# One key tile of each half added to the next by a DMA that GpSimd issues, and row sums of two tiles a step later

## What was changed

Tiles 6 and 7 of a half are no longer both summed by TensorE. When the weighted product of tile 7 is done, and after GpSimd's five adds of the half, GpSimd issues a DMA that adds the slot of tile 6 to the slot of tile 7 in place. TensorE waits for it and sums tile 7's slot and `acc_p`: in step 11 (first half) and in step 3 of the next unit (second half). ScalarE writes over tile 6's slot only when the DMA has ended. The last unit sums as before, in step 10, with other PSUM banks.

```diff
--- before.py
+++ after.py
@@ -476,10 +476,11 @@
 LOAD_AFTER = 2
 
 
-BY_PE, BY_PE_LAST = (6, 7), (3, 5, 6, 7)
-BY_POOL, BY_POOL_LAST = (tuple(kt for kt in range(KT) if kt not in d) for d in (BY_PE, BY_PE_LAST))
+BY_DMA, BY_PE_LAST = (6, 7), (3, 5, 6, 7)
+BY_POOL, BY_POOL_LAST = (tuple(kt for kt in range(KT) if kt not in d) for d in (BY_DMA, BY_PE_LAST))
 LAST = UNITS - 1
-SUM0, SUM1 = 10, 2
+SUM0, SUM0_LAST, SUM1 = 11, 10, 3
+assert SUM1 < BY_DMA[0]
 EARLY = 12
 SUSES = ESTEPS * HG + 2
 assert SUSES % SBANKS == 0
@@ -498,12 +499,12 @@
 
 
     first = isinstance(u, int) and u == 0
-    return SUSES * u + HG * s + h + (1 if first or (s, h) > (SUM1 + 1, 1) else 0) + (1 if (s, h) > (SUM0 + 1, 3 if is_last(u) else 1) else 0)
+    return SUSES * u + HG * s + h + (1 if first or (s, h) > (SUM1 + 1, 1) else 0) + (1 if (s, h) > ((SUM0_LAST + 1, 3) if is_last(u) else (SUM0 + 1, 1)) else 0)
 
 
 def sum_use(u, h):
 
-    return SUSES * u + HG * (SUM0 + 1) + (5 if is_last(u) else 3) if h == 0 else SUSES * (u + 1) + (0 if is_last(u) else HG * (SUM1 + 1) + 2)
+    return SUSES * u + (HG * (SUM0_LAST + 1) + 5 if is_last(u) else HG * (SUM0 + 1) + 3) if h == 0 else SUSES * (u + 1) + (0 if is_last(u) else HG * (SUM1 + 1) + 2)
 
 
 def is_last(u):
@@ -765,8 +766,8 @@
         hT_lo = placed("slot1", "f_hT_lo", [Q, P], F32R)
         last_den_c = placed("slot1", "f_den_c", [RC])
         last_rec_c = placed("slot1", "f_rec_c", [RC])
-        py = [pe_s[:, 0], pe_s[:, 2]]
-        pf = [pe_s[:, 1], po[:, :]]
+        py = [pe_s[:, 0], pe_s[:, 1]]
+        pf = [pe_s[:, 2], po[:, :]]
 
         ones_set = sem("a_ones_set")
         s_done = sem("a_s_done")
@@ -774,6 +775,8 @@
         pv_done = sem("a_pv_done")
         padd_done = sem("a_padd_done")
         tile_summed = sem("a_tile_summed")
+        acc_ready = sem("a_acc_ready")
+        acc_ended = sem("a_acc_ended")
         po_taken = sem("a_po_taken")
         o_out, den_out, rec_out = ffn.o_out, ffn.den_out, ffn.rec_out
         den_in = sem("a_den_in")
@@ -808,7 +811,7 @@
             return pe_s[:, score_use(0 if isinstance(u, int) and u == 0 else 1, s, h) % SBANKS]
 
         def sum_bank(u, h):
-            return pe_s[:, h if is_last(u) else sum_use(1, h) % SBANKS]
+            return pe_s[:, h + 1 if is_last(u) else sum_use(1, h) % SBANKS]
 
         def maxima_tiles(u, s):
 
@@ -890,6 +893,14 @@
 
         @block.gpsimd
         def _(pool):
+            def end_acc(u, r, h):
+
+                pool.wait_ge(pv_done, ESTEPS * u + KT * h + BY_DMA[1] + 1)
+                pool.sem_inc(acc_ready, 1)
+                pool.dma_start(probs[:, (ESTEPS * r + KT * h + BY_DMA[1]) % SLOTS],
+                               probs[:, (ESTEPS * r + KT * h + BY_DMA[0]) % SLOTS],
+                               accum_op=ALU.add).then_inc(acc_ended, DMA)
+
             def unit(u, r, turn):
 
                 by_pool = BY_POOL_LAST if is_last(u) else BY_POOL
@@ -906,6 +917,8 @@
                             before = acc_p[:, h]
                         nc.gpsimd.tensor_tensor(acc_p[:, h], before, probs[:, (ESTEPS * r + s) % SLOTS],
                                                 ALU.add).then_inc(padd_done, 1)
+                    if not is_last(u):
+                        end_acc(u, r, h)
 
             units(pool, unit)
             tiles.gpsimd_program(pool)
@@ -921,7 +934,9 @@
                 if exists(old_u):
                     if is_last(old_u) and old_kt in BY_PE_LAST:
                         act.wait_ge(tile_summed, summed_last(old_h, old_kt))
-                    elif not is_last(old_u) and old_kt in BY_PE:
+                    elif not is_last(old_u) and old_kt == BY_DMA[0]:
+                        act.wait_ge(acc_ended, DMA * (2 * old_u + old_h + 1))
+                    elif not is_last(old_u) and old_kt == BY_DMA[1]:
                         act.wait_ge(s_done, sum_use(old_u, old_h))
                     else:
                         act.wait_ge(padd_done, added(old_u, old_h, old_kt))
@@ -954,7 +969,7 @@
                             outputs(u, 0)
                         if h == 1 and s == SUM1 + 1 and exists(u - 1):
                             sums(u - 1, 1)
-                        if h == (3 if is_last(u) else 1) and s == SUM0 + 1:
+                        if (s, h) == ((SUM0_LAST + 1, 3) if is_last(u) else (SUM0 + 1, 1)):
                             sums(u, 0)
                     if is_last(u) and s == ESTEPS - 2:
                         normalise_y(0, 0)
@@ -985,6 +1000,7 @@
                         reciprocals(u - 1)
                     if is_last(u) and s == 1:
                         ffn.split_weights(dve)
+                        dve.wait_ge(s_done, sum_use(u - 1, 1))
                         ffn.first_outputs(dve, on, o_hi)
 
             nc.vector.memset(ones[:, :], 1.0).then_inc(ones_set, 1)
@@ -1030,7 +1046,9 @@
                 pd = sum_bank(u, h)
                 if not is_last(u):
                     pe.wait_ge(s_taken, sum_use(u, h) - SBANKS)
-                alone = [] if is_last(u) else [probs[:, (ESTEPS * r + KT * h + kt) % SLOTS] for kt in BY_PE]
+                alone = [] if is_last(u) else [probs[:, (ESTEPS * r + KT * h + BY_DMA[1]) % SLOTS]]
+                if not is_last(u):
+                    pe.wait_ge(acc_ended, DMA * (2 * u + h + 1))
                 for n, tile in enumerate(alone):
                     for head in range(HG):
                         nc.tensor.matmul(pd[head * DH:(head + 1) * DH, :], ones[:, :], tile[:, head],
@@ -1083,7 +1101,7 @@
                     if is_last(u):
                         weighted(u, r, s)
                         sum_tile_last(r, s)
-                        if s == SUM0:
+                        if s == SUM0_LAST:
                             sums(u, r, 0)
                         if s - EARLY in (0, 1):
                             project(s - EARLY, s - EARLY)
```

## What the kernel has to compute

```python
def _L0_attn_ref(hidden_state, Wq, bq, Wk, bk, Wv, bv, Wo, bo):   # 4 x 1024 x 512, 16 heads of 32
    q = _split_head(hidden_state @ Wq.T + bq)
    k = _split_head(hidden_state @ Wk.T + bk)
    v = _split_head(hidden_state @ Wv.T + bv)
    scores = jnp.einsum('bhqd,bhkd->bhqk', q, k) * scale
    probs = jax.nn.softmax(scores, axis=-1)
    out = jnp.einsum('bhqk,bhkd->bhqd', probs, v)
    ...
    return out @ Wo.T + bo
...
x = x + _layernorm(_L0_attn_ref(_layernorm(x, axis=-1), ...), axis=-1)
x = x + _layernorm(_L0_ffn_ref(_layernorm(x, axis=-1), ...), axis=-1)   # dense layer plus top-2 of 8 LoRA experts
```

## Where the time went without the edit

| | before |
|---|---|
| median of three runs (lowest, highest) | 1476.35 us (1474.47, 1477.02) |
| the profiled execution: time, span | 1474.01 us, 1472.2 us |
| TensorE (PE) busy | 1433.2 us, 97% |
| VectorE (DVE) / ScalarE (ACT) / GpSimd (POOL) busy | 977.2 / 795.7 / 933.6 us |
| from 400 to 1200 us: PE, DVE, ACT, POOL busy | 798.08, 553.12, 543.57, 668.70 us |
| the same stretch: granted clock, DMA share, GB/s | 1.00, 0.32, 76 |
| TensorE's share of the chain that ended last | 74% |

### Profiler output for the unedited kernel

The page is one execution under the profiler, slowest core; times in us unless marked ns, Lnnn a source line. Parts: engine busy times, 40 slices in busy tenths (PEclk is TensorE's granted clock), DMA queues, the critical chain, the costliest instruction groups (busy, mean ns, idle before and its releaser), DMA issues.

```text
span 1472.2 us, 24444 instructions
## 1 busy us (share of the span) xinstructions
PE 1433.2 (97%) x7600; PEld 885.3 (60%) x7600; DVE 977.2 (66%) x1588; ACT 795.7 (54%) x1444; POOL 933.6 (63%) x386
## 2 busy tenths in 40 slices
PE   6999999989999999999999999999999989999996
PEld 5887888854444554544444544454544358888885
DVE  5534434767776776776776776776776647888885
ACT  5323222115666666666666676666666744444443
POOL 0000000007888888878878878878878757888884
PEclk9999999989999999999999999999999999999999
DMA  7476454742314414404404404404400423444441
GB/s 280 166 199 250 178 178 149 200 142 63 82 39 115 90 37 109 97 30 109 110 17 109 109 22 105 110 29 96 110 17 9 154 74 88 139 118 141 118 118 44
DMA packets 116329, 160.06 MB, mean 109 GB/s; under 512 B 15236, under 2 KB 66052, under 8 KB 116228
## 3 DMA queue, kind: packets, MB, share of 16 engines
q1 hardware_dynamic: 116232, 158.79, 38.7%
HBM read 98.92 MB, written 59.24 MB: 107 GB/s over the span
## 4 chain that ended last, share of the span: by engine, by line
PE 74%; DVE 1%; issue 1%; ACT 1%; POOL 0%; DMA 0%; POOLq 0%; DVEq 0%
PE a_s L1004 18%; PE a_o L1014 17%; PE m_pm L593 15%; PE a_s L77 9%; PE a_o L77 4%; PE a_s L1036 4%; PE m_pm L77 3%; PE a_s L1040 2%; PE m_pm L1004 1%; PE m_pm L1529 1%; DVE m_nmax L608 1%; PE a_s L1023 0%; ACT a_probs L932 0%; PE m_pm L1551 0%; DMA a_vs<-v_d 0%
## 5 line engine op out<-in xcount | busy, mean ns | idle before, releaser
L608 DVE TENSOR_REDUCE m_nmax<-m_pm 128x1 f32<-128x1024 f32 x512 | 602.7, 1217 | 236.3 <-PE m_pm L593 234.1
L932 ACT ACTIVATE a_probs<-a_s 128x512 f32<-128x512 f32 x960 | 524.1, 598 | 194.9 <-PE a_s L1004 176.9
L907 POOL TENSOR_TENSOR a_acc_p<-a_acc_p,a_probs 128x2048 f32<-128x2048 f32 x124 | 573.6, 4626 | 12.4 <-ACT a_probs L932 1.0
L1004 PE MATMUL a_s<-m_q,m_k 98*128 98x512 f32 x960 | 368.2, 425 | 6.0 <-DVE a_ones L990 4.3
L593 PE MATMUL m_pm<-m_k,m_q 96*128 96x512 f32 x1024 | 325.2, 400 | 3.1 <-DVE m_nmax L608 3.1
L1004 PEld LDWEIGHTS a_s<-m_q,m_k 98*128 98x128 f32 x960 | 181.1, 189 | 241.6 <-ACT a_probs L932 178.3
L907 POOL TENSOR_TENSOR a_acc_p<-a_probs 128x2048 f32<-128x2048 f32 x32 | 147.2, 4602 | 220.7 <-ACT a_probs L932 220.7
L1014 PE MATMUL a_o<-a_probs,a_vs 128*32 128x512 f32 x2048 | 273.6, 606 | 0.7 <-ACT a_probs L932 0.7
L593 PEld LDWEIGHTS m_pm<-m_k,m_q 96*128 96x128 f32 x1024 | 192.0, 190 | 44.3 <-DVE m_nmax L608 6.6
L241 POOL TENSOR_TENSOR q_rstd<-q_veps,q_mhalf 128x4 f32<-128x4 f32 x8 | 8.1, 1015 | 227.8 <-DVE q_veps L316 227.8
L77 PE MATMUL q_pp<-q_xT_hi,q_w_hi 128*128 128x512 f32 x256 | 104.0, 406 | 1.4 <-DVE q_xT_lo L324 1.4
(11 more groups left out here) (136 smaller groups left out, 1901.1 us busy)
## 6 DMA issues: line engine op xcount, KB each, us to landing
qk_hi<-q_o_hi SPq DMA_DIRECT2D x64, 256.0 KB, 2.3
qk_lo<-q_o_lo SPq DMA_DIRECT2D x64, 256.0 KB, 2.5
m_q<-qk_hi SPq DMA_DIRECT2D x32, 512.0 KB, 6.5
m_k<-qk_hi SPq DMA_DIRECT2D x32, 512.0 KB, 13.7
v_d<-q_o_v SPq DMA_DIRECT2D x32, 256.0 KB, 2.3
m_q<-qk_lo SPq DMA_DIRECT2D x16, 512.0 KB, 8.8
m_k<-qk_lo SPq DMA_DIRECT2D x16, 512.0 KB, 13.0
a_vs<-v_d SPq DMA_DIRECT2D x16, 512.0 KB, 15.1
```

What stands on the lines that cost most here:

```text
L608: self.nc.vector.tensor_reduce(self.nmax[:, r, m:m + 1], self.pm[:, m % 2], AX.X, ALU.max, negate=True).then_inc(self.taken[m % 2], 1)
L907: nc.gpsimd.tensor_tensor(acc_p[:, h], before, probs[:, (ESTEPS * r + s) % SLOTS], ALU.add).then_inc(padd_done, 1)
L932: nc.scalar.activation(probs[:, (ESTEPS * r + s) % SLOTS, h], score_bank(u, s, h), ACT.Exp, scale=SCALE).then_inc(s_taken, 1)
L1004: nc.tensor.matmul(score_bank(u, s, h), mx.k[r][0:STACK, h, kt * P:(kt + 1) * P], mx.q[r][0:STACK, h, half * QH:(half + 1) * QH], start=Tr ...
```

## Expected

TensorE was taken as the bound, busy 798.08 of 800 us. From 1476.35 us, 25.6 us of row sums came off and 2 us for second halves were added: 1453 us, range 1447 to 1482.

## On the chip

Faster: a run takes 1.2% less time than it did.

The changed kernel takes 1458.56 us, median of four runs (1457.32 to 1459.55), against 1476.68 us before (1474.47 to 1478.77). The ratio is 0.9876, 95% interval 0.9853 to 0.9898: 18.1 us less, where 23.4 us less was the likeliest case of the prediction. The profiled executions have spans of 1456.8 and 1472.2 us.

What follows compares the result with a forecast made beforehand.

Steps and rivals of the forecast that it cites:

- the likeliest case of the prediction: All 30 changed sums: transfers land just in time, a few us lost in second halves, kernel takes 1453 us.
- the 2 us charged elsewhere: Second halves of units: transfers meet the operand loads and may stall a microsecond or so; 2 us added in all.
- What a tile's row sum costs TensorE, and that it is all won back: TensorE in the 15 units before the last: 30 tile sums of 0.85 us, 25.6 us, all on the end-setting path.
- That GpSimd has room for the issue: GpSimd before each half: idles 4.11 us, 3.25 us once TensorE is faster, so an issue of 1 to 2 us fits.
- That the transfer lands within about 10 us: Between GpSimd's adds (23.3 us) and the sum (33.6 us): about 10 us for issue and transfer; transfer 7 to 10 us.
- That the last unit matters only by its banks and one wait: Last unit: keeps its order but for one wait and two swapped banks; no loss charged there.

## Looking back

### Why the prediction was right on the direction and the range, and missed one wait

The changed kernel took 1458.56 us against 1476.68 before. The forecast was 1453 us, in a range of 1447 to 1482. The gain is that of 30 row sums that TensorE no longer computes, 0.86 us each; what is missing from it is mainly one wait of 10.8 us for the last transfer. That the total still came within 6 us of the forecast is in part luck: some 12 us were lost that the forecast did not reckon with, while the 2 us charged elsewhere were not lost and 3.8 us were won after attention, for a cause not known.

- **What a tile's row sum costs TensorE, and that it is all won back: right.** The forecast was 0.85 us for each of 30 tiles, 25.6 us, because TensorE is busy all through attention. Measured, a step with a sum fell from 5.64 to 4.78 us, and a half from 27.14 to 26.28 us, 0.86 us each. From 400 to 1100 us TensorE is busy 699.11 us of 700 in the trace after, 699.30 before. With TensorE summing both tiles again and no transfer, but the changed PSUM banks and VectorE's extra wait kept, the kernel took 1476.54 us, so these two bring nothing without the shorter sums.
- **That GpSimd has room for the issue: right.** Its five adds last 23.2 us (the forecast reads 23.3 off the same rows), and the issue takes 0.88 us out of 3.1 us of idle time.
- **That the transfer lands within about 10 us: right, with less loss than charged.** The estimate was 7 to 10 us for the transfer, with about 10 us of room for it and its issue; the median was 7.3 us. The forecast charged 2 us for second halves, whose transfers meet the next unit's operand loads. Some do take longer, 9.2 us at most in the kernel without the last transfer, but still land in time: from 400 to 1100 us there is no wait for a transfer at all. With the sums one step earlier there were 25 such waits in that stretch, most of them behind work that TensorE still had, and the kernel took 1465.16 us: the transfer lands 2.8 us before its sum, less than a step of 3.07 us.
- **That the last unit matters only by its banks and one wait: wrong, and this is where the missing time went.** The forecast put every transfer into the steady state. But attention runs in units 0 to 15 of two halves each, and the last transfer, from the second half of unit 14, is awaited in the last unit. Steps near the end hold fewer or no plain scores for maxima and last 2.67 and then 2.12 us (TensorE's weighted products start at 1117.23, 1119.90, and at 1125.76, 1127.88 us), while GpSimd's five adds are still 23.2 us of work. The transfer was issued at 1129.51 us, 2.2 us before TensorE was ready for the sum at 1131.75. There it also met the FFN's loads, issued from 1123.70 us, and took 12.93 us instead of 7.3. TensorE waited 10.82 us. With this one transfer left out and TensorE summing both tiles there, **the kernel took 1447.74 us: one transfer in 30 cost 10.8 us**, net of the 0.86 us it saves there.
- **How the wait divides.** With the FFN's loads held back until that transfer had landed, it took 6.95 us and TensorE waited 5.1 us; so the loads beside it made 5.7 us of the wait and the late issue 5.1 us. In the steady state the sum comes 10.2 us after the issue (730.47 to 740.64), here 2.2 us. Of the 7.9 us between, 5.3 are TensorE's shorter steps (from the half's first add to the sum 28.0 us instead of 33.4), and 2.6 are GpSimd's later issue, nearly all of it a pause of 2.5 us between GpSimd's adds at 1117.7 us. Holding the loads back is no cure: the first output projection then waited 9.1 us, and the kernel took 1464.65 us.

The shorter steps could be read from the trace before the change. Two weighted products of the last unit's first steps, 2.14 us apart there:

```profile
1149.09 1.06 PE L1014 MATMUL a_o<-a_probs,a_vs 128*32 128x512 f32 x8
1151.23 1.06 PE L1014 MATMUL a_o<-a_probs,a_vs 128*32 128x512 f32 x8
```

The account by the two traces, whose spans differ by 15.4 us and not by 18.1, as the traced execution of before took 1474.01 us, 2.7 less than the median: the copy of the last weighted product of unit 14 starts at 1147.03 us before and at 1123.70 us after, 23.3 us won. That is 29 sums of 0.86 us less 1.5 us by which GpSimd's first add starts later in the trace after (331.35 against 329.88 us), before any transfer; over the six traces this start lies between 329.1 and 331.4 us. The same copy of the last unit starts at 1196.48 and 1184.84 us, so 11.7 us are lost between: the wait of 10.8 us and the two groups of matmuls behind it, which took 1.93 and 1.73 us instead of 1.04, less the 0.86 us of the last shorter sum. From there to the end it is 275.7 us before and 272.0 us after, 3.8 us won. The cause of this last gain stays open. Every kernel with transfers had 272.0 to 273.7 us there. Before, GpSimd idles 5.5 us ahead of the FFN's first product, in the kernel without transfers 3.7 us, both with no recorded cause, and 1.65 us after. Open too is the pause of 2.5 us between GpSimd's adds at 1117.7 us. The four kernels with transfers have it in this half, with 2.5 to 2.8 us, and the two without transfers do not; no run here shows why.

The transfer's median of 7.3 us, and 6.9 us at least, can be set beside two statements. The Trainium skill, "DMA: Bandwidth & Descriptors", section "Anatomy of one DMA — SWDGE (gpsimd) path", gives 2.0 us plus bytes / 436e3 for a plain DMA issued by GpSimd, an estimate of 4.4 us for 1 MB; the Trainium skill, "Collectives: The Full Stack", section "The bandwidth ceiling: the fold count and why AG ≠ RS ≠ AR", says of the reducing step of a collective that its add needs two source reads and that it so runs at half the rate of a copy. Carried over to this transfer, that is an estimate of 2.0 + 4.8 = 6.8 us by both pages. The trace agrees to within 0.5 us in the median. On the last transfer the Trainium skill, "DMA: Bandwidth & Descriptors", section "Issuing engines are not separate DMA queues", says that DMAs of all issuing engines run on the same 16 DMA engines and interleave; the trace agrees, with 12.93 us beside the FFN's loads and 6.95 us without them.

### What to carry to other kernels

A resource with slack in the steady state may have none where the loop ends. Recompute the distance from producer to consumer for the last iterations, where the bound engine's steps get shorter while the helper's work does not, and look at what is loaded there for the next stage. Where one instance of thirty has no room, leave that one as it was: here that brought 10.8 us on top of the 18.1 us that the change won. When a step's order is moved for a transfer, measure the margin by moving it back one step; here that brought a wait in nearly every sum and 6.6 us.

### What the runs showed that was not expected

While TensorE idled for 10.82 us the granted clock fell to the lower of its two levels, and the matmuls behind the wait took almost twice as long. Busy times by stretch of the kernel after (us; PE, PEld, DVE, ACT, POOL with counts; granted clock; DMA share; GB/s):

```profile
1120.00:1131.00 11.00, 10.43 (x58) 3.75 (x58) 1.98 (x2) 9.83 (x20) 10.56 (x4) 1.00 0.56 182
1131.00:1142.00 11.00, 0.75 (x6) 0.30 (x2) 11.00 (x2) 0.73 (x2) 10.70 (x2) 0.70 1.00 253
1142.00:1146.00 4.00, 3.43 (x17) 0.78 (x17) 1.90 (x4) 1.09 (x2) 0.00 (x0) 0.55 0.71 194
1146.00:1150.00 4.00, 4.00 (x26) 1.45 (x30) 0.00 (x0) 2.54 (x5) 2.31 (x1) 1.00 0.41 111
```

The clock is 0.55 of full speed from 1142 to 1146 us (0.5 being the 1.2 GHz level) and full again by 1146 us. The wait so cost TensorE some 1.6 us more than its own length.

VectorE's work on operands in SBUF can slow a great deal while GpSimd adds. The same subtraction, of 128 x 2048 elements, before (GpSimd adding) and then after (GpSimd idle):

```profile
1174.96 6.50 DVE L719 TENSOR_TENSOR s_o_lo<-f_on,s_o_hi 128x2048 fp32r<-128x2048 f32 x1
```

```profile
1155.95 2.29 DVE L720 TENSOR_TENSOR s_o_lo<-f_on,s_o_hi 128x2048 fp32r<-128x2048 f32 x1
```

An overlap alone does not do it. In the kernel without transfers the same subtraction starts at 1173.81 us, 0.5 us ahead of one of GpSimd's adds (1174.31). It keeps its 2.29 us, and it is the add that takes longer, 6.24 us instead of 4.6:

```profile
1173.81 2.29 DVE L720 TENSOR_TENSOR s_o_lo<-f_on,s_o_hi 128x2048 fp32r<-128x2048 f32 x1
```

The Trainium skill, "SBUF — State Buffer", section "Who interferes with whom", says that a VectorE instruction with two SBUF inputs contends with GpSimd instructions that read SBUF; the traces agree, with 6.50 against 2.29 us. The same section of the Trainium skill says that DMA traffic does not contend with the engines. The traces agree here as well: ScalarE's exponential has a mean of 598 ns before and after, though the DMA share from 400 to 1200 us rose from 0.32 to 0.51.
